# One kernel, four layers: the ternary layer as a five-step pipeline, attention loops written out, query boxes spread by ScalarE

### What is the reference?

```python
def rmsnorm(x, w):
    return x * rsqrt(mean(square(x)) + 1e-8) * w
def activation_quant(x):                      # one scale for each row
    scale = 127.0 / clip(max(abs(x)), 1e-5)
    return clip(round(x * scale), -128, 127) / scale
def bitlinear(x, norm_w, w):                  # w is rounded to -1, 0, 1 times one scale
    return activation_quant(rmsnorm(x, norm_w)) @ weight_quant(w).T
# L1 feed-forward on layernorm(x); hidden = 512
h = bitlinear(x, norm1_w, w1)
h = act_scale * square(relu(h)) + act_bias
y = bitlinear(h, norm2_w, w2)
# L2 attention, 16 heads: the gate of a pair of boxes multiplies the softmax's exponentials
g = relu(sin_cos(100 * log_box_relations(boxes)) @ Wg.T + bg)
mn = softmax(log(clip(g, 1e-6)) + a)
```

### What does the change do?

The ternary layer takes one group of four tiles a step, and five groups are in flight, each at another part of the work. ScalarE takes the rectified sums from PSUM, VectorE squares them, ScalarE applies gain and bias and sums the squares, GpSimd (three tiles of four) and VectorE (one) multiply with the norm's weights, ScalarE rounds by adding a large constant, TensorE transposes the rounded values in float32, and ScalarE subtracts the constant as it takes them from PSUM. The scales of layer norm, RMS norm and rounding are joined to one scale a row; the two clipping passes are gone. `run_steps` writes all steps out, without a loop, for every stage that uses it. In the box attention ScalarE spreads the query boxes, GpSimd the key boxes only, and VectorE's order is another.

```diff
 def run_steps(engine, tiles, parts, step, slots=RINGS):
-    def step_at(n):
+    for n in range(-max(parts), tiles - min(parts)):
         step(*[Step(0, n + k, 0, slots) if 0 <= n + k < tiles else None for k in parts])
-
-    for n in range(-max(parts), slots):
-        step_at(n)
-    with engine.Fori(0, (tiles - slots) // slots - 1) as i:
-        base, rounds = engine.snap(i * slots), engine.snap(i * 16)
-        for m in range(slots):
-            step(*[Step(base, slots + m + k, rounds, slots) for k in parts])
-    for n in range(tiles - slots, tiles - min(parts)):
-        step_at(n)
...
-                        nc.vector.tensor_scalar(act[:, b, s, :], psum[:, STREAMS * b + s, :], from_int[:, b, s:s + 1], 0.0, ALU.mult,
-                                                ALU.max).then_inc(relu_ready, 1)
...
-                    nc.vector.tensor_scalar(work[:, b, :, :], act[:, b, :, :], -ROUND, 127.0, ALU.add, ALU.min).then_inc(hidden_lowered, 1)
-                    dve.wait_ge(hidden_lowered, n0 + (b + 1))
-                    nc.vector.tensor_scalar(hidden_ints[:, b, :, :], work[:, b, :, :], -128.0, None, ALU.max).then_inc(hidden_ints_ready, 1)
...
+    parts = (2, 1, 0, -1, -2)
...
+            def quantize(group):
+                b = group.of(2)
+                for s in streams:
+                    last = nc.vector.scalar_tensor_tensor(weighted[:, b, s, :], tile_of(g, group.t * STREAMS + s), mean_var[:, b, s, 0:1],
+                                                          norm1_rows[:, :], ALU.subtract, ALU.mult)
+                last.then_inc(weighted_ready, 1)
+                wait_tile(dve, weighted_ready, group)
+                nc.vector.tensor_reduce(top[:, b, :], weighted[:, b, :, :], X, ALU.max, apply_absolute_value=True).then_inc(top_ready, 1)
+                wait_tile(dve, top_ready, group)
+                wait_tile(dve, input_scale_ready, group)
...
+                for s in streams:
+                    last = nc.vector.tensor_scalar(rounded[:, b, P * s:P * s + P], weighted[:, b, s, :], to_int[:, b, s:s + 1], ROUND,
+                                                   ALU.mult, ALU.add)
+                last.then_inc(rounded_ready, 1)
...
+            def square(group):
+                b = group.of(2)
+                wait_part(dve, squares_summed, group, STREAMS - 1, lag=2)
+                for s in streams:
+                    wait_part(dve, relu_ready, group, s)
+                    nc.vector.tensor_tensor(squared[:, b, s, :], relu[:, s, :], relu[:, s, :], ALU.mult).then_inc(squared_ready, 1)
...
+            def weigh_hidden(group):
+                b = group.of(2)
+                wait_part(dve, hidden_rounded_ready, group, STREAMS - 1, lag=2)
+                for s in range(on_pool, STREAMS):
+                    wait_part(dve, activated, group, s)
+                    nc.vector.tensor_tensor(hidden_weighted[:, b, s, :], act[:, b, s, :], norm2_rows[:, :], ALU.mult).then_inc(weighted_by_dve, 1)
...
+            def hidden_scales(group):
+                b = group.of(2)
+                wait_part(dve, weighted_by_pool, group, on_pool - 1, on_pool)
+                wait_part(dve, weighted_by_dve, group, STREAMS - on_pool - 1, STREAMS - on_pool)
+                nc.vector.tensor_reduce(top2[:, b, :], hidden_weighted[:, b, :, :], X, ALU.max, apply_absolute_value=True).then_inc(top2_ready, 1)
+                wait_tile(dve, top2_ready, group)
+                wait_tile(dve, hidden_scale_ready, group)
+                nc.vector.tensor_tensor(top_scaled2[:, b, :], top2[:, b, :], hidden_scale[:, b, :], ALU.mult).then_inc(top_scaled2_ready, 1)
...
+            def step(far, a, b, c, d):
+                if c:
+                    mean_squares(c)
+                if b:
+                    square(b)
+                if d:
+                    add_output(d)
+                if c:
+                    hidden_scales(c)
+                if a:
+                    quantize(a)
+                if far:
+                    statistics(far)
+                    moments(far)
+                    variances(far)
+                if b:
+                    weigh_hidden(b)
+
+            run_steps(dve, groups, parts, step)
...
+            def weigh_hidden(group):
+                b = group.of(2)
+                wait_part(pool, hidden_rounded_ready, group, STREAMS - 1, lag=2)
+                for s in range(on_pool):
+                    wait_part(pool, activated, group, s)
+                    nc.gpsimd.tensor_tensor(hidden_weighted[:, b, s, :], act[:, b, s, :], norm2_rows[:, :], ALU.mult).then_inc(weighted_by_pool, 1)
...
+            def turn_hidden(group, s):
+                wait_part(pe, hidden_rounded_ready, group, s)
+                if s >= 2:
+                    wait_part(pe, hidden_kept, group, s - 2)
+                else:
+                    wait_part(pe, hidden_kept, group, s + 2, lag=1)
+                for c in range(chunks):
+                    last = nc.tensor.transpose(turn_banks[s % 2][:, P * c:P * c + P], hidden_rounded[:, s, P * c:P * c + P], g.ident[:, :])
+                last.then_inc(hidden_turned, 1)
...
+            def step(far, a, b, c, d):
+                if c:
+                    turn_hidden(c, 0)
+                    turn_hidden(c, 1)
+                if a:
+                    turn_inputs(a)
+                if c:
+                    turn_hidden(c, 2)
+                    turn_hidden(c, 3)
+                if a:
+                    hide(a)
+                if c:
+                    put_out(c)
+
+            run_steps(pe, groups, parts, step)
...
+            def rectify(group):
+                for s in streams:
+                    wait_part(acte, hidden_ready, group, s)
+                    wait_part(acte, squared_ready, group, s, lag=1)
+                    nc.scalar.activation(relu[:, s, :], hidden_banks[s], ACT.Relu).then_inc(relu_ready, 1)
...
+                for s in streams:
+                    wait_part(acte, squared_ready, group, s)
+                    nc.scalar.activation(act[:, b, s, :], squared[:, b, s, :], ACT.Identity, bias=act_bias_col[:, 0:1],
+                                         scale=act_gain[:, b, s:s + 1]).then_inc(activated, 1)
+                    wait_part(acte, squares_summed, group, s, lag=1)
+                    nc.scalar.activation(unused[:, s, :], squared[:, b, s, :], ACT.Square, bias=act_bias_col[:, 0:1], scale=act_gain[:, b, s:s + 1],
+                                         accum_out=square_sum[:, b, s:s + 1]).then_inc(squares_summed, 1)
+
+            def round_hidden(group):
+                b = group.of(2)
+                wait_tile(acte, to_int2_ready, group)
+                for s in streams:
+                    wait_part(acte, hidden_turned, group, s, lag=1)
+                    nc.scalar.activation(hidden_rounded[:, s, :], hidden_weighted[:, b, s, :], ACT.Identity, bias=round_cols[:, 0:1],
+                                         scale=to_int2[:, b, s:s + 1]).then_inc(hidden_rounded_ready, 1)
+
+            def keep_hidden(group, s):
+                wait_part(acte, hidden_turned, group, s)
+                wait_tile(acte, output_ready, group, 1)
+                nc.scalar.activation(hidden_T[:, s, :], turn_banks[s % 2], ACT.Identity, bias=round_cols[:, 1:2]).then_inc(hidden_kept, 1)
+
+            def keep_inputs(group):
+                wait_tile(acte, inputs_turned, group)
+                wait_part(acte, hidden_ready, group, STREAMS - 1, lag=2)
+                nc.scalar.activation(ints_T[:, group.of(2), :], input_bank, ACT.Identity, bias=round_cols[:, 1:2]).then_inc(ints_kept, 1)
...
+            def step(far, a, b, c, d):
+                if b:
+                    rectify(b)
+                    activate(b)
+                if c:
+                    round_hidden(c)
+                    keep_hidden(c, 0)
+                    keep_hidden(c, 1)
+                if a:
+                    keep_inputs(a)
+                if c:
+                    keep_hidden(c, 2)
+                    keep_hidden(c, 3)
+
+            run_steps(acte, groups, parts, step)
...
-            def spread_boxes(tile):
+            def spread_keys(tile):
                 s = tile.of(2)
                 wait_tile(pool, boxes_turned, tile, 2)
                 f = box_features[:, bass.ds(tile.t, 1), :, :].rearrange("p a m k -> p (a m k)")
-                nc.gpsimd.tensor_copy(query_boxes[:, s, :, :].rearrange("p m (r k) -> p m r k", k=kinds),
-                                      bcast(f[:, 0:2 * kinds], [(kinds, 2), (0, P // kinds), (1, kinds)]))
                 nc.gpsimd.tensor_tensor(key_boxes[:, s, :, :].rearrange("p m (r k) -> p m r k", k=kinds),
                                         bcast(f[:, 2 * kinds:4 * kinds], [(kinds, 2), (0, P // kinds), (1, kinds)]),
-                                        bcast(same_key[:, :], [(0, 2), (kinds, P // kinds), (1, kinds)]), ALU.mult).then_inc(boxes_spread, 1)
```

(132 more changed lines are left out.)

238 lines of the change are left out of this document (55 added, 183 removed).

### What did one profiled run look like?

The page is one execution under the profiler, slowest core; times in us unless marked ns, Lnnn a source line. Parts: engine busy times, 40 slices in busy tenths (PEclk is TensorE's granted clock), DMA queues, the critical chain, the costliest instruction groups (busy, mean ns, idle before and its releaser), DMA issues. The chain is left out here.

```text
span 4373.6 us, 89948 instructions
## 1 busy us (share of the span) xinstructions
PE 3053.0 (70%) x31028; PEld 2385.4 (55%) x31028; DVE 2797.5 (64%) x7665; ACT 2046.2 (47%) x4483; POOL 1892.6 (43%) x1853
## 2 busy tenths in 40 slices
PE   5998179999521126999999601994999399932995
PEld 4776046666411115888888600773777277732553
DVE  4776866666567766888888520225776677765555
ACT  3674045555234444767777300442666166611331
POOL 3664111111111105766667256553665366557442
PEclk9998589999655557999999655996999599955997
DMA  3000033333499703323222111223000000011225
GB/s 73 13 11 6 0 112 129 123 128 124 95 194 154 84 0 100 94 86 95 90 89 89 45 37 50 74 70 96 13 12 5 3 1 0 1 66 47 63 66 152
DMA packets 276071, 294.09 MB, mean 67 GB/s; under 512 B 40918, under 2 KB 227162, under 8 KB 275290
## 3 DMA queue, kind: packets, MB, share of 16 engines
q1 hardware_dynamic: 250842, 251.81, 23.5%
q0 software_dynamic: 16640, 34.37, 2.3%
q10 hardware_dynamic: 8320, 4.19, 0.3%
HBM read 133.14 MB, written 157.16 MB: 66 GB/s over the span
## 5 line engine op out<-in xcount | busy, mean ns | idle before, releaser
L1258 POOL TENSOR_TENSOR l1x_rstd<-l1x_var_eps,minus_half 128x1 f32<-128x1 f32 x64 | 37.0, 578 | 509.8 <-DVE l1x_var_eps L1458 509.7
L1115 PE MATMUL l1f_psum<-ident_bf,l1f_hidden_ints 128*128 128x128 bf16 x256 | 30.2, 311 | 291.1 <-DVE l1f_hidden_ints L1060 291.1
L2876 POOL DMA_INDIRECT regions_out<-l3e_answers,l3e_answer_row x136 | 134.8, 991 | 156.5 <-DVE l3e_answers L3008 153.2
L1115 PEld LDWEIGHTS l1f_psum<-ident_bf,l1f_hidden_ints 128*128 128x128 bf16 x256 | 26.0, 145 | 300.4 <-DVE l1f_hidden_ints L1060 300.4
L411 POOL TENSOR_TENSOR l3a_probs<-l3a_probs,l3a_negmax 128x1024 f32<-128x1024 f32 x64 | 121.6, 1900 | 137.3 <-DVE l3a_negmax L629 137.3
L411 POOL TENSOR_TENSOR l3x_probs<-l3x_probs,l3x_negmax 128x1024 f32<-128x1024 f32 x64 | 121.6, 1900 | 135.4 <-DVE l3x_negmax L629 135.4
L411 POOL TENSOR_TENSOR l0x_probs<-l0x_probs,l0x_negmax 128x1024 f32<-128x1024 f32 x64 | 121.6, 1900 | 135.3 <-DVE l0x_negmax L629 135.3
L2477 POOL DMA_INDIRECT rows_out<-l2f_answers,l2f_answer_row x128 | 122.5, 957 | 130.8 <-DVE l2f_answers L2575 83.1
L1695 POOL TENSOR_TENSOR l2x_embedding<-l2x_relation 128x512 f32<-128x512 f32 x64 | 81.4, 1272 | 211.2 <-DVE l2x_relation L1799 211.2
L2921 PE MATMUL l3e_psum<-l3e_w_in,l3e_rows_T 128*128 x272 | 155.1, 652 | 19.7 <-issue 13.4
L2960 ACT ACTIVATE l3e_rows_T<-l3e_psum,l3e_ln_shift,l3e_ln_scale 128x128 f32<-128x128 f32 x136 | 62.2, 457 | 205.0 <-PE l3e_psum L2914 205.0
(11 more groups left out here) (510 smaller groups left out, 11348.5 us busy)
## 6 DMA issues: line engine op xcount, KB each, us to landing
regions_in<-zeros SPq DMA_DIRECT2D x1, 33800.0 KB, 256.8
next_keys<-l1x_next_keys SPq DMA_DIRECT2D x64, 512.0 KB, 2.6
next_values<-l1x_next_values SPq DMA_DIRECT2D x64, 512.0 KB, 2.8
l2x_keys_T<-next_keys SPq DMA_DIRECT2D x64, 512.0 KB, 3.7
l2x_values<-next_values SPq DMA_DIRECT2D x64, 512.0 KB, 3.6
l3e_rows<-regions_in SPq DMA_DIRECT2D x136, 65.0 KB
rows_in<-zeros SPq DMA_DIRECT2D x1, 8320.0 KB, 59.7
l2f_rows<-rows_in SPq DMA_DIRECT2D x32, 260.0 KB, 2.6
```

Source lines behind the costliest of these rows:

```text
L2876: pool.indirect_dma_start(rows_out[:, :], bass.IndirectOffsetOnAxis(answer_row[:, b, :], 0), answers[:, b, :], None).then_inc(answers_sent ...
```

### What were the times without the change?

| | before |
|---|---|
| median of 3 runs | 4378.15 us (4376.51 to 4379.44) |
| the profiled execution: time / span | 4375.71 / 4373.6 us |
| TensorE busy | 3053.0 us (70%) |
| VectorE busy | 2797.5 us (64%) |
| ScalarE busy | 2046.2 us (47%) |
| GpSimd busy | 1892.6 us (43%) |
| mean granted TensorE clock | 0.832 |

### Did it help?

The kernel now needs 5.2% less time.

The changed kernel takes 4152.43 us (median of 4 runs, 4148.92 to 4153.78) against 4377.74 us for the kernel before on the same chip: ratio 0.9484, 95% interval 0.9467 to 0.95. The profiled span falls from 4373.6 to 4151.0 us, by 222.6 us.

A forecast was written before the change was run, and what follows sets the result against it. The prediction took the ternary layer as bound by a chain of hand-overs with no engine saturated, and the box attention's start by the clearing stores. Sum: 4378 - 150 - 26 - 36 - 5, about 4160 us; range 4110 to 4215.

The forecast's parts named there:

- The layer's rate: Ternary layer: about 14 us a group for VectorE and for ScalarE, 16 us a step with hand-overs, end near 1465 us.
- The box attention's start: First box attention instruction at 1512 us instead of 1662, its weights queued behind the clearing stores: 150 us saved.
- The loop's returns: Box attention: five returns of its loop cost about 26 us together, and straight code has none.
- The one return that the forecast quoted: Box attention: the loop's way back lengthens GpSimd's idle time from 2.81 to 9.88 us.
- The box attention's tile: Query box copy on ScalarE and earlier query projections take 0.6 us off an 11.31 us tile: about 36 us in 60 tiles.
- The other stages: The attentions other than the box attention gain some 5 us together.
- The strongest way to the other side: Straight code not fetched ahead: 7 us gap every eight tiles of five attentions, 280 us, giving 4508 us; slower had chance 0.03.

### Why was the prediction right in its sum and its main cause, and wrong about the box attention's tile?

The main cause is the rewritten ternary layer: five groups overlap, and VectorE has 199.54 us of work in it instead of 329.68. With the former layer put back alone, the kernel took 4311.52 us instead of 4152.43; the stretch from the layer's first scale to the box attention took 485.7 us, as it did before (484.8), where the changed kernel takes 327.0. That is about 158 us of the 225. How it divides between overlap and saved work was not measured. The forecast of 4160 us lies 8 us above the 4152.43 measured.

- **The layer's rate: right in kind, the layer faster than forecast.** For a group, four tiles of 128 rows, the forecast had about 14 us of VectorE and of ScalarE, and 16 us a step. In 100 us of the steady part, 6.7 steps of 14.94 us, ScalarE works 94.09 us and VectorE 83.21: 14.1 and 12.4 us a group. Hand-overs cost less than 1 us a step, as ScalarE, the busiest engine, hardly ever waits. The forecast put the layer's end near 1465 us; it came at 1423.
- **The box attention's start: the right gate.** The forecast said that the layer would end too early to be used in full, because the box attention's weights stand in one queue behind the stores of zeros, and put the start at 1512 us. It came at 1495. The first weight load was 48.49 us in issue. With the 33.8 MB store moved to a later stage, that issue took 0.33 us, the box attention began 47.8 us sooner, and the kernel took 4099.30 us: 53 us less, which the store held back. The two errors, an end 42 us early and a start 17 us early, differ for that reason: behind the gate the layer's own speed counts for nothing. The term was 150 us; 157.8 were measured, and another 9.5 came from an earlier start of the layer.
- **The loop's returns: right for the kernel before, too small as a price of looping.** Forecast: 26 us for the five returns of the box attention's loop. In the trace of before they cost 26.6 us over a plain tile. The one return that the forecast quoted costs 7.05, five of which would be 35; the other four cost 4.3 to 5.2, so the sum is right, but the row given for it isn't a typical one. With the loop put back into the changed kernel, though, the returns cost 50.4 us in that attention, and the kernel 58 in all, with two gaps in TensorE's issue (4.18 and 2.72 us at one return) instead of one. Behind such a gap TensorE's granted clock, 1.00 ahead of it, stood at 0.50 for some 9 us, which the forecast didn't price. The Trainium skill, "Runtime: NRT & Kernel Launch", section "Instruction fetch mechanics", says that fetching runs ahead in order only, and that a taken branch to code outside of the window held must fetch before it goes on. The gap at the return and the lack of one in the code written out agree with that; no run here shows the fetch itself.
- **The box attention's tile: right size by luck, wrong reason.** Forecast: 0.6 us less a tile, since GpSimd loses a copy of 0.40 us for which TensorE waits, and since the query projections are kept earlier. Measured: 11.31 to 10.72 us. But the step that added up the two parts failed. With the copy back on GpSimd a tile took 10.85 us, with VectorE's former order 10.69, with both undone 11.31: they are substitutes, not terms of a sum. And the copy and TensorE's wait don't set the tile: the stretch that holds them, from one embedding on GpSimd to its next product, took 7.45 us with the copy there and without it. The whole difference lies in the other stretch, from that product to the next embedding, 3.87 us with both parts undone and 3.27 in the changed kernel. What the forecast missed is most likely a clash, read from the traces: VectorE's normalizing, 0.34 us by itself, took 1.10 us (with both undone) when it began inside GpSimd's 1.06 us product, and ended 0.14 us behind it. Either part moves one of the two out of the way. The Trainium skill, "SBUF — State Buffer", section "SBUF: two separate sides", says that the two engines share a pair of ports as an exclusive lock for a whole instruction, also where VectorE has two SBUF inputs and GpSimd reads SBUF. Both hold here. The traces agree for VectorE, which kept its 0.34 us where it began first; that GpSimd is held in its turn no row shows, as its product took 1.06 us also where it began 0.11 us before the normalizing ended.
- **The other stages: a term of 5 us, measured as 9.5 gained and 5.6 lost.** The gain lies ahead of the ternary layer, about half of it (4.8 us) in the context attention, whose tiles of 8.63 to 8.92 us in the loop became an even 8.71; 3.1 us come before that attention's first score and 1.7 behind its last. The attentions of layers 0 and 3 keep their tile of about 5.5 us. The loss, which the forecast had put at nothing, lies behind the box attention: 3.7 us of it between its last embedding and the expert layer's first send (42.2 to 45.9 us). With VectorE's former order that stretch took 42.0 us, but with the new order it took about 43.3 in the kernels with the store moved and with the former ternary layer, so the order isn't shown to be its cause. Beside the copy on ScalarE the new order brings nothing measurable: without it the kernel took 4148.11 us, and the two intervals overlap. With the copy on GpSimd it is worth 0.46 us a tile (11.31 to 10.85).
- **The strongest way to the other side fell.** It was that the code written out is not fetched ahead and pays a gap of 7 us every eight tiles, up to 4508 us. The box attention's steady tiles took 10.72 us in the code written out, and no gap in TensorE's issue of that kind stands among its waits there.

### What carries over to other kernels?

A stage that becomes faster is worth only what its successor can take up: look for what the next stage's first load stands behind, here a store that isn't needed for a long time, and move that before speeding up further. Where two engines alternate in tight order, look in the trace for one instruction whose time differs from its usual one, and see whether it ends with the other engine's; then one shift is enough. Parts that cure the same delay must be undone together as well as singly, or each looks useless.

### What did the runs show of the hardware that was not expected?

- The same store of 33.8 MB from one SBUF tile of zeros took 258.9 to 261.2 us in three kernels on one chip and 279.0 and 279.2 us in two on another (256.8 and 257.9 in the kernels before and after). The kernel before, which asks for the box attention's weights long behind the store, took 4379.85 us on the first of these chips and 4378.76 on the second. A kernel whose next stage waits for the store feels it: with both parts of the box attention undone, that attention began 31.6 us later on the second chip than in the changed kernel.
- An issue on the sync engine's queue is itself held when a large store stands ahead that hasn't landed: 48.49 and 77.18 us for a load that took 0.33 us to issue where the store was moved away.
- A loop's return in the box attention cost about 10 us with the changed tile and about 5 us before, and TensorE's issue had a second gap there. Behind the gap TensorE's granted clock stood at 0.50 for some 9 us, against 1.00 ahead of it.
- VectorE's 128x128 normalizing took 0.34, 0.56 or 1.10 us (medians of 64 tiles), by where it fell against one GpSimd product of 1.06 us.
